# Spectrum products with real and imaginary parts on the partitions, key features summed before their product

### What is the reference?

```python
x = L0_attn_u
xn = _layernorm(x, axis=-1)
...
for n in range(ORDER):                        # ORDER = 2
    v_fft = jnp.fft.rfft(v, n=n_fft, axis=-1)
    h_fft = jnp.fft.rfft(h[n], n=n_fft, axis=-1)
    y = jnp.fft.irfft(v_fft * h_fft, n=n_fft, axis=-1)[..., :L]
    v = y * x[:, n]
...
x = x + hyena(xn) + moe0(xn)
...
k = _fm((x @ wk + bk).reshape(B, N, H, Dh))   # elu(t) + 1
kv = jnp.einsum('bnhd,bnhe->bhde', k, v)
```

### Which lines change?

The turn is now the stationary operand and the 512 columns the moving one, so that the spectrum comes out with its real parts on partitions 0 to 63, its imaginary parts on 64 to 127, and the transform's columns along the free axis. The products are three operations of DVE (one on 128 partitions, two on 64 that read one half and write the other) and one sum on GpSimd; their result is already what `rows_back` takes as its weights, so `turn_y` and `turned_y` go. The filter's real parts are copied by ScalarE and doubled onto the other half by four DMA transfers (`filter_half`); its imaginary parts are copied by DVE twice, once negated, into 16 tiles, of which eight lie over X. X is therefore loaded again, behind the first convolution's products, and GpSimd adds the output bias to it at the head of the second convolution's products instead of ahead of the first's. The fill of zeros waits for the four transfers. In the second layer DVE adds the two parts of the key features, and one product takes their sum where two took the parts.

```diff
@@ -243,6 +242,9 @@
         W1S = view(small + 4 * D, FH, parts=EMB)
         W2S = view(small + 4 * D + FH, 2 * D, parts=FH + 1)
         WOUT = view(small + 6 * D + FH, D)
+        HIM = [view(at, CH) for at in (*range(rX, rX + 8 * CH, CH), rY + 7 * CH, small, rH + 16 * CH, rF + 8 * CH,
+                                       *range(s0, s0 + 4 * CH, CH))]
+        assert len(HIM) == NJ and T * D == 8 * CH and s0 + 4 * CH <= rI + 6528 and 2 * 2 * D == CH
 
         SCO, COR, RNK, WGT3 = (view(s0 + 8 * P + NI * 8 * n, NI, 8) for n in range(4))
...
@@ -630,6 +633,7 @@
             sp.wait_ge(res_out, T)
             sp.dma_start(MI, dft_i).then_inc(ld_dft, 16)
             sp.wait_ge(fill_set, 4)
+            sp.wait_ge(ld_half, 16 * (NJ // 4))
             to = xrows.rearrange("(p n r) d -> p n r d", p=P, n=ZPARTS)
             for n in range(ZPARTS):
                 sp.dma_start(to[:, n], ZERO.unsqueeze(1).broadcast_to((P, XROWS // P // ZPARTS, RW)))\
@@ -640,6 +644,9 @@
                   .then_inc(st_wexp, 16)
             sp.wait_ge(st_wexp, 32)
 
+            sp.wait_ge(prod_in, NJ)
+            for n in range(4):
+                sp.dma_start(X[:, 8 * n:8 * n + 8, :], x[:, 8 * n:8 * n + 8, :]).then_inc(ld_x[n], 16)
             sp.wait_ge(gated, NI // 2)
             for dst, src in ((UP1, w_up), (WAT, w_at)):
                 sp.dma_start(dst, src).then_inc(ld_w1, 16)
...
@@ -769,25 +776,18 @@
                 pool.wait_ge(h_dec, j + 1)
                 filter_bias(nc.gpsimd, j).then_inc(h_ready[0], 1)
 
-            pool.wait_ge(s1_mm, NI)
-            pool.wait_ge(ln_xn[0], normed_by(0, NCH))
-            pool.wait_ge(ln_xn[1], normed_by(1, NCH))
-            for n in range(NCH):
-                ins = nc.gpsimd.tensor_tensor(out=X[:, TPC * n:TPC * (n + 1), :], in0=X[:, TPC * n:TPC * (n + 1), :],
-                                              in1=BOUT.unsqueeze(1).broadcast_to((P, TPC, D)), op=ALU.add)
-            ins.then_inc(bout_in, 1)
-
             for q in range(2 * NJ):
                 if q == NJ:
+                    for n in range(NCH):
+                        pool.wait_ge(ld_x[n // 2], 32)
+                        xs = X[:, TPC * n:TPC * (n + 1), :]
+                        ins = nc.gpsimd.tensor_tensor(out=xs, in0=xs, in1=BOUT.unsqueeze(1).broadcast_to((P, TPC, D)),
+                                                      op=ALU.add)
+                    ins.then_inc(bout_in, 1)
                     pool.wait_ge(gated, NI // 2)
                     nc.gpsimd.memset(WB1[:, :, :], 0.0).then_inc(pool_set, 1)
                 pool.wait_ge(prod_in, q + 1)
-                if q >= 2:
-                    pool.wait_ge(ti_mm, q - 1)
-                s = q % 2
-                nc.gpsimd.tensor_tensor(out=YS[:, s, :, 0, :], in0=T1[:, s, :, 0, :], in1=T2[:, s, :, 1, :],
-                                        op=ALU.subtract)
-                nc.gpsimd.tensor_tensor(out=YS[:, s, :, 1, :], in0=T1[:, s, :, 1, :], in1=T2[:, s, :, 0, :],
+                nc.gpsimd.tensor_tensor(out=T1[:, q % 3, :], in0=T1[:, q % 3, :], in1=T2[:, q % 2, :],
                                         op=ALU.add).then_inc(y_in, 1)
...
@@ -950,12 +950,18 @@
                     act.wait_ge(d_mm, J - 1)
                 nc.scalar.activation(ZT[:, J % 2, :], PS[J % 2], ACT.Copy).then_inc(t_in, 1)
 
-            def turned_y(q):
-
-                act.wait_ge(ti_mm, q + 1)
-                if q >= 2:
-                    act.wait_ge(di_mm, q - 1)
-                nc.scalar.activation(YT[q % 2], PS[4 + q % 2], ACT.Copy).then_inc(ti_in, 1)
+            def filter_re(j):
+
+                act.wait_ge(d_mm, j + 1)
+                if j == 0:
+                    act.wait_ge(rt_w, 2)
+                nc.scalar.activation(HRE[0:HALF_P, j, :], PS[2 + j % 2][0:HALF_P, :], ACT.Copy).then_inc(spec_re, 1)
+
+            def filter_half(n):
+
+                act.wait_ge(spec_re, 4 * (n + 1))
+                act.dma_start(HRE[HALF_P:P, 4 * n:4 * (n + 1), :], HRE[0:HALF_P, 4 * n:4 * (n + 1), :])\
+                   .then_inc(ld_half, 16)
 
...
+                    turned_z(j + 1)
+                if j and j % 4 == 0:
+                    filter_half(j // 4 - 1)
+                filter_re(j)
+            filter_half(NJ // 4 - 1)
             for c in range(2):
                 for i in range(NI):
                     spread_copy(NI * (c + 1) + i)
-                for step in range(NJ + 4):
+                for step in range(NJ + 3):
...
@@ -1332,9 +1342,12 @@
                 router0(1, step)
             for j in range(NJ):
                 dve.wait_ge(d_mm, j + 1)
-                nc.vector.tensor_copy(H[:, :, GPB * j:GPB * (j + 1), :].rearrange("p r g c -> p g r c"),
-                                      bank(2 + j % 2, GPB, 2, 4 * NI)).then_inc(spec_in, 1)
-            router0(1, 8)
+                im = PS[2 + j % 2][HALF_P:P, :]
+                nc.vector.tensor_copy(HIM[j][0:HALF_P, :], im)
+                nc.vector.tensor_scalar(out=HIM[j][HALF_P:P, :], in0=im, scalar1=-1.0, scalar2=None, op0=ALU.mult)\
+                  .then_inc(spec_in, 1)
...
@@ -1362,17 +1375,20 @@
             def spectrum_products(q):
 
                 c, j = divmod(q, NJ)
+                at = NJ // 2 * c + j % (NJ // 2)
                 dve.wait_ge(d_mm, NJ + q + 1)
                 if q == 0:
                     dve.wait_ge(spec_in, NJ)
+                    dve.wait_ge(ld_half, 16 * (NJ // 4))
                 if q >= 2:
                     dve.wait_ge(y_in, q - 1)
-                xs = bank(2 + q % 2, GPB, 2, 4 * NI)
-                first = NGR // 2 * c + GPB * j % (NGR // 2)
-                for part, dst in ((0, T1), (1, T2)):
-                    h = H[:, part, first:first + GPB, :].unsqueeze(2).broadcast_to((P, GPB, 2, 4 * NI))
-                    ins = nc.vector.tensor_tensor(out=dst[:, q % 2], in0=xs, in1=h, op=ALU.mult)
-                ins.then_inc(prod_in, 1)
+                if q >= 3:
+                    dve.wait_ge(di_mm, q - 2)
+                zs, top, low = PS[2 + q % 2], slice(0, HALF_P), slice(HALF_P, P)
+                nc.vector.tensor_tensor(out=T1[:, q % 3, :], in0=zs, in1=HRE[:, at, :], op=ALU.mult)
+                nc.vector.tensor_tensor(out=T2[top, q % 2, :], in0=zs[low, :], in1=HIM[at][low, :], op=ALU.mult)
+                nc.vector.tensor_tensor(out=T2[low, q % 2, :], in0=zs[top, :], in1=HIM[at][top, :], op=ALU.mult)\
+                  .then_inc(prod_in, 1)
 
             def gate_rows(R):
...
@@ -1596,6 +1612,12 @@
                     nc.vector.tensor_tensor(out=xs, in0=o.rearrange("p (t d) -> p t d", d=D), in1=xs, op=ALU.add)\
                       .then_inc(y_sum, 1)
 
+            def key_sum(j):
+
+                dve.wait_ge(k_exp, j + 1)
+                k = KVS[:, j % 3, :, 0:P]
+                nc.vector.tensor_tensor(out=k, in0=k, in1=KEX[:, j % 3], op=ALU.add).then_inc(k_sum, 1)
+
             def query_features(c):
...
@@ -1796,29 +1821,18 @@
                 pe.wait_ge(t_in, J + 1)
                 if 2 <= J < NJ + 2:
                     pe.wait_ge(spec_in, J - 1)
+                    pe.wait_ge(spec_re, J - 1)
                 if J >= NJ + 2:
                     pe.wait_ge(prod_in, J - NJ - 1)
-                for n in range(GPB):
-                    ins = mm(PS[2 + J % 2][:, P * n:P * (n + 1)], ZT[:, J % 2, P * n:P * (n + 1)], TURNF,
-                             start=True, stop=True)
-                ins.then_inc(d_mm, 1)
-
-            def turn_y(q):
+                mm(PS[2 + J % 2], TURNF, ZT[:, J % 2, :], start=True, stop=True).then_inc(d_mm, 1)
+
+            def rows_back(q):
 
                 pe.wait_ge(y_in, q + 1)
-                if q >= 2:
-                    pe.wait_ge(ti_in, q - 1)
-                for n in range(GPB):
-                    ins = nc.tensor.transpose(PS[4 + q % 2][:, P * n:P * (n + 1)], YGROUP[:, q % 2, n, :], IDENT)
-                ins.then_inc(ti_mm, 1)
-
-            def rows_back(q):
-
-                pe.wait_ge(ti_in, q + 1)
                 if q >= 2:
                     pe.wait_ge(w_in, q - 1)
                 for n in range(GPB):
-                    ins = mm(PS[6 + q % 2][:, P * n:P * (n + 1)], YT[q % 2][:, P * n:P * (n + 1)], TURNI,
+                    ins = mm(PS[6 + q % 2][:, P * n:P * (n + 1)], T1[:, q % 3, P * n:P * (n + 1)], TURNI,
                              start=True, stop=True)
                 ins.then_inc(di_mm, 1)
...
@@ -1987,16 +1999,14 @@
 
             def key_value_sum(i):
 
-                pe.wait_ge(k_exp, i + 1)
+                pe.wait_ge(k_sum, i + 1)
                 if i >= NCH:
                     pe.wait_ge(kv_mask, 1)
                 for h in range(2):
                     t = 2 * i + h
                     o = PS[7][:, 256 * (t // NI):256 * (t // NI) + P + 1]
-                    mm(o, KVS[:, i % 3, h, 0:P], KVS[:, i % 3, h, P:2 * P + 1], start=(t % NI == 0), stop=False,
-                       skip_group_check=True)
```

(51 more changed lines are left out.)

### What did one profiled run look like?

How to read it: one execution, slowest core, us unless ns; L and a number is a source line. 1 busy time by engine, 2 the same in 40 slices (tenths; PEclk the granted TensorE clock), 3 DMA queues, 4 the chain that set the end, 5 groups by cost and what they waited for, 6 DMA issues and landing times.

```text
span 694.3 us, 11489 instructions
## 1 busy us (share of the span) xinstructions
PE 584.5 (84%) x3698; PEld 517.1 (74%) x3698; DVE 410.0 (59%) x1090; ACT 307.9 (44%) x567; POOL 299.8 (43%) x296
## 2 busy tenths in 40 slices
PE   4999999999999999999999889888188516999760
PEld 2979989899888988888878778766177416878650
DVE  6859985054214533445478689885167416576685
ACT  5451164656335651435765466565046103363320
POOL 5700133055114551563335856855633672544350
PEclk9999999999999999999999999999679957999995
DMA  7250399999995303432222221132111211222516
GB/s 230 90 242 1 107 159 145 147 140 139 147 144 153 131 1 97 94 91 77 61 72 79 84 74 42 47 111 62 55 38 42 65 53 35 74 59 66 160 43 242
DMA packets 80321, 67.71 MB, mean 98 GB/s; under 512 B 6965, under 2 KB 73078, under 8 KB 79463
## 3 DMA queue, kind: packets, MB, share of 16 engines
q1 hardware_dynamic: 75798, 57.85, 40.9%
q0 software_dynamic: 4320, 8.92, 3.8%
q10 hardware_dynamic: 146, 0.21, 0.1%
HBM read 34.05 MB, written 32.91 MB: 96 GB/s over the span
## 4 chain that ended last, share of the span: by engine, by line
PE 54%; issue 11%; another core or an unknown queue 11%; DVE 11%; POOL 5%; ACT 5%; DMA 2%; SPq 0%; POOLq 0%; ACTq 0%; DVEq 0%
PE banks L1691 7%; PE banks L1692 7%; PE banks L1693 7%; PE banks L1802 6%; PE banks L1821 3%; PE banks L1909 3%; PE banks L1791 3%; PE banks L2062 2%; PE banks L1777 2%; PE banks L1776 2%; PE banks L1812 2%; PE banks L2047 1%; POOL arena L848 1%; DMA arena<-result_rows 1%
## 5 line engine op out<-in xcount | busy, mean ns | idle before, releaser
L833 POOL DMA_INDIRECT result_rows<-arena x71 | 68.9, 970 | 78.9 <-DVE arena L1565 59.5
L818 POOL DMA_INDIRECT expert_rows<-arena x64 | 62.3, 973 | 32.5 <-issue 17.5
L848 POOL TENSOR_TENSOR arena<-arena 128x512 f32<-128x512 f32 x32 | 42.5, 1327 | 70.9 <-DVE arena L1525 70.8
L1374 DVE TENSOR_TENSOR arena<-banks,arena 128x512 f32<-128x512 f32 x64 | 41.2, 686 | 49.8 <-PE banks L1802 49.2
L2062 PE MATMUL banks<-arena 128*128 x284 | 39.9, 285 | 32.0 <-issue 32.0
L1525 DVE TENSOR_TENSOR arena<-banks,arena 128x512 f32<-128x512 f32 x48 | 33.0, 688 | 51.1 <-PE banks L1693 34.2
L2062 PEld LDWEIGHTS banks<-arena 128*128 128x128 f32 x284 | 36.1, 199 | 33.2 <-issue 33.2
L1909 PEld LDWEIGHTS banks<-arena 128*128 128x128 f32 x384 | 49.4, 193 | 8.5 <-POOL arena L848 5.8
L1909 PE MATMUL banks<-arena 128*128 128x128 f32 x384 | 51.9, 279 | 3.8 <-POOL arena L848 3.8
L788 POOL TENSOR_TENSOR arena<-arena 128x256 f32<-128x256 f32 x32 | 23.3, 728 | 67.9 <-DVE arena L1374 67.7
L1038 ACT ACTIVATE rows_hi<-banks 128x256 fp32r<-128x256 f32 (+1 forms) x36 | 13.7, 380 | 86.5 <-remote 57.4
(11 more groups left out here) (278 smaller groups left out, 1670.0 us busy)
## 6 DMA issues: line engine op xcount, KB each, us to landing
expert_rows<-arena SPq DMA_DIRECT2D x12, 1430.0 KB, 30.1
arena<-expert_weights SPq DMA_DIRECT2D x64, 128.0 KB
arena<-expert_rows SPq DMA_DIRECT2D x71, 65.0 KB
arena<-result_rows SPq DMA_DIRECT2D x8, 512.0 KB, 6.5
arena<-in_x SPq DMA_DIRECT2D x4, 512.0 KB, 6.8
arena<-in_dft_f SPq DMA_DIRECT2D x1, 2048.0 KB, 10.6
normed_hi<-xnt_hi SPq DMA_DIRECT2D x1, 2048.0 KB, 6.3
normed_lo<-xnt_lo SPq DMA_DIRECT2D x1, 2048.0 KB, 10.8
```

The lines of the kernel that those rows point to most:

```text
L818: pool.indirect_dma_start(out=xrows, out_offset=bass.IndirectOffsetOnAxis(ap=SLOT[:, k, t:t + 1], axis=0), in_=XNF[:, t, :], in_offset=Non ...
L833: pool.indirect_dma_start(out=yrows, out_offset=bass.IndirectOffsetOnAxis(ap=DEST[:, i, n:n + 1], axis=0), in_=YB[:, i % YBUFS, n, :], in_ ...
L848: nc.gpsimd.tensor_tensor(out=AM0[slot % 2], in0=AM0[slot % 2], in1=WB0[:, m, :], op=ALU.mult).then_inc(weighted, 1)
L1374: ins = nc.vector.tensor_tensor(out=dst[:, q % 2], in0=xs, in1=h, op=ALU.mult)
```

### How fast was the old version?

| | |
|---|---|
| median of 3 runs | 693.28 us (687.64 to 696.26) |
| the profiled execution | 696.06 us, span 694.3 us, mean granted clock 0.944 |
| TensorE busy | 584.5 us (84%) |
| DVE busy | 410.0 us (59%) |
| ScalarE busy | 307.9 us (44%) |
| GpSimd busy | 299.8 us (43%) |
| chain that ended last | PE 54%, issue 11%, other 11%, DVE 11%, POOL 5%, ACT 5%, DMA 2% |

### What did the forecast say?

The prediction took TensorE to bind the convolutions. To 693 us it added 57 for the later second convolution, minus 7 for its loop, 1 for tail, 3 for keys, plus about 3 for clock: 49 more, 742 us, range 722 to 757.

### What happened to the run time?

Run time went up by 8.1%.

The changed kernel takes 746.13 us (median of 10 runs, 743.07 to 748.57), the kernel before 692.09 us (685.47 to 696.5): a ratio of 1.0814, 95% interval 1.0778 to 1.0849, so 8% slower. Both profiled executions lie some 4 us above the median of their kernel, so their difference, 54.3 us, is near that of the medians, 54.0.

A forecast was written before the change was run, and what follows sets the result against it.

The forecast's parts named there:

- The main cause: Between the convolutions: X's reload, issued at about 255 us behind the late fill and gate weights, makes all engines wait; 57 us later.
- The chain of terms: Sync engine's queue: filter spectra end at 122.4 us, fill starts about 129, X issued about 255, second convolution's first sum about 271.
- The strongest way to the other side: Sync engine's queue: the fill does not hold it, X lands in time, only savings remain, 674 us; chance of faster 0.06.
- The gain of the loops: Both convolutions' loops: each of 32 steps of 2.66 us loses `turn_y`, 0.44 us, saving 14 us.
- the tails: Ends of the convolutions' loops: some 2 us saved besides the steps' 14 us; 1 us of tail entered the sum.
- "fit": Convolution loops: DVE's three operations, about 2.0 us a step, and GpSimd's sum, 1.33, both stay under TensorE's 2.22 us.
- a clock that falls while TensorE idles: During TensorE's idle time of some 60 us before the second convolution's products: the clock falls, costing about 3 us.
- The key features: Second layer: dropping half of the key products saves TensorE about 7 us where it does not bind alone; counted as 3.
- second convolution's first sum later: Start of the second convolution's products: first sum at about 271 us instead of 214.4, 57 us later.
- its loop and tail shorter, without the clock: Second convolution: its 16 steps save 7 us and its tail 1; the first loop's gain vanishes in the wait.

### Why was the prediction right in direction and mechanism, and where its terms were off?

**The main cause was forecast, and the runs show it.** The changed kernel overwrites the residual X with the filter's spectra and loads it again. The sync engine issues that load behind a fill of zeros, which now starts 48 us later because it waits for the filter's doubled halves, and behind the stored gate weights. GpSimd, and behind it every engine, waits for X at the head of the second convolution: TensorE for 58.7 us in one piece. This is the main cause: the second convolution's first sum comes 55.8 us later than before, and the whole program 54.3. With the fill started early the kernel took 700.6 us, without the load 699.8, with both changes 688.3, against 746.1 with neither and 692.1 before. With the same load issued by ScalarE instead, while the fill ran, the kernel took 695.9 us (689.4 before, on that chip).

**The chain of terms held almost to the microsecond.** The fill was put at about 129 us (128.65 measured), the issue of X at about 255 (254.42), the second convolution's first sum at about 271 (270.22, 55.8 later than the 214.44 of before). That could be read from the kernel before: the fill held the sync engine's queue for 117.56 us there, from 80.98 on, and what stood behind it came when it was done. The strongest way to the other side, that the queue would not be held, did not happen. Part of the closeness is luck: the filter ended 1.4 us later than the 122.4 that was taken from the kernel before, and its last half landed 4.8 us behind that and not 7; the two nearly cancel.

**The gain of the loops was mis-sized: 14 us, with 2 more for the tails, were counted, and 9.8 came.** From the first transpose of the first convolution's loop to the first product behind it TensorE took 181.96 - 137.05 = 44.9 us before and 178.33 - 138.31 = 40.0 after; for the second convolution it is 44.9 and 40.0 in the kernel with early fill and X kept. The step that was mis-sized is that three operations of DVE and one sum of GpSimd "fit" under TensorE's 2.22 us a step, so that all of the 0.44 us that a step loses would be gained. DVE's timeline in the changed kernel, 141 to 176 us (L1388 to L1390 are the three products):

```profile
140.82 0.69 DVE L1388 TENSOR_TENSOR arena<-banks,arena 128x512 f32<-128x512 f32 x1 [15.34 <-PE banks L1827]
141.52 0.69 DVE L1389 TENSOR_TENSOR arena<-banks,arena 64x512 f32<-64x512 f32 x1
142.23 0.68 DVE L1390 TENSOR_TENSOR arena<-banks,arena 64x512 f32<-64x512 f32 x1
142.94 0.69 DVE L1388 TENSOR_TENSOR arena<-banks,arena 128x512 f32<-128x512 f32 x1
```

and TensorE's beside it (L1827 is the spectrum, L1835 the inverse turn, L1848 the first product behind the loop):

```profile
143.06 1.10 PE L1827 MATMUL banks<-arena 128*128 128x512 f32 x2 [0.54 <-DVE arena L1390]
144.31 1.16 PE L1835 MATMUL banks<-arena 128*128 128x128 f32 x8 [0.16 <-POOL arena L790]
...
174.37 1.16 PE L1835 MATMUL banks<-arena 128*128 128x128 f32 x8 [0.89 <-POOL arena L790]
176.49 1.16 PE L1835 MATMUL banks<-arena 128*128 128x128 f32 x8 [0.96 <-POOL arena L790]
178.33 0.70 PE L1848 MATMUL banks<-arena 128*128 128x256 f32 x2 [0.69 <-ACT arena L970]
```

A step of DVE takes 2.12 us without a gap, one of TensorE 2.19, and from 144.31 us on TensorE works without a gap until two inverse turns are left: in the middle of the loop the step fits, and TensorE still sets it. It does not fit at the ends. There TensorE waits 0.54 and 0.16 us for the first products and 0.89 and 0.96 for the last two sums, which come behind three operations of DVE each and have no other work of TensorE beside them; the kernel before waits 0.22 and 0.21 us in their place. That is 2.1 us a loop, and 16 x 0.44 = 7.0 less 2.1 are the 4.9 that came. The 2 us for the tails did not come either.

**One cost was left out: the filter's own loop.** DVE copies each imaginary part twice, and each copy of 64 partitions takes 0.69 us, as the one copy of 128 partitions did before. DVE has no gap there, so the loop's step is 1.43 us instead of 1.33, and the first convolution's loop starts at 138.31 us instead of 137.05.

**The clock cost about what was counted, but in two places, of which one was foreseen; that the sum fits is luck.** 3 us were put down for a clock that falls while TensorE idles. From 213 to 270 us, without any work of TensorE, the granted clock is 0.53. After the wait TensorE's first eight passes took 2.07 us where 1.05 is usual; from 271.50 to 275.29 it did what takes 2.19 us in the later steps, so 1.6 us were lost. A second fall, which the prediction did not have, came at the loop's end, with 2.1 us: the stretch behind the loop took 16.3 us instead of 14.1, at a granted clock of 0.53 from 305 to 312 us.

**The key features were counted as 3 us; this stays open.** From the first mixture's start to the end of the program the two profiles take 424.7 us before (from 269.58) and 424.5 after (from 324.09), so no gain shows there. But this stretch takes from 413.5 to 427.0 us in the traces of the five kernels that have the key change, and 413.1 in the kernel before with the key change alone: it varies from trace to trace by more than 3 us, so the traces cannot settle it. Over its runs the key change alone gave a ratio of 0.997, interval 0.9933 to 1.0007.

**The sum.** From trace to trace it is the whole of 748.6 - 694.3 = 54.3 us. The prediction was 5 us short, above all by a gain of the second loop that was put too high and by the keys:

| term, us | forecast | measured |
|---|---|---|
| second convolution's first sum later | 57 | 55.8 |
| its loop and tail shorter, without the clock | -7 - 1 | -5.0 |
| clock | 3 | 1.6 + 2.1 |
| keys (measured: all behind the first mixture's start) | -3 | -0.2 |
| sum | 49 | 54.3 |

### What carries over to other kernels?

When a change frees space by overwriting something that must then be loaded again, the price is not the load's own 10 us but all that stands ahead of it in the engine that issues it: read from the trace when that engine is next free, and issue the load from another one if that is late. Before a long background transfer is made to wait for a short one, check that anybody waits for the short one: here the filter's doubled halves landed later beside the fill, 9.3 us instead of 4.2, at no cost, while the wait moved the second convolution's first sum by 43 us. And when an engine's work is cut, look beyond the step in the loop's middle: at its first and last steps the chain of the other engines stands alone, and here it took back 2.1 of 7.0 us a loop.

### What did the runs show of the hardware that was not expected?

An operation of DVE cost the same on 64 partitions as on 128 here: 0.69 us for 512 fp32 columns from PSUM in both forms, so the product that was split into two halves became a second product.

TensorE's clock fell behind some loops and not behind others that ended with the same waits. At the end of the second convolution's loop the changed kernel's TensorE waits three times, 0.89 and 0.96 us for GpSimd's last two sums and 0.69 us for a copy, and the granted clock of the stretch from 305 to 312 us is 0.53, near the lower of its two levels (1.2 and 2.4 GHz); the kernel before, with `turn_y` still between the products, waits 0.21 and 0.69 us there and stays at 1.00 from 249 to 270 us. The windows of the changed kernel (stretch, length, busy us and count of PE, PEld, DVE, ACT, POOL, granted clock, DMA share, GB/s):

```profile
276.00:305.00 29.00, 27.32 (x176) 21.20 (x174) 26.36 (x39) 13.73 (x25) 16.46 (x13) 1.00 0.28 96
305.00:312.00 7.00, 6.14 (x18) 5.04 (x19) 0.38 (x1) 2.06 (x3) 3.56 (x3) 0.53 0.01 2
312.00:324.00 12.00, 12.00 (x57) 10.55 (x56) 4.46 (x7) 0.00 (x0) 0.13 (x1) 0.99 0.37 88
```

and its TensorE timeline from 305 to 325 us:

```profile
305.17 1.95 PE L1835 MATMUL banks<-arena 128*128 128x128 f32 x8 [0.96 <-POOL arena L790]
307.80 1.22 PE L1848 MATMUL banks<-arena 128*128 128x256 f32 x2 [0.69 <-ACT arena L970]
308.81 1.06 PE L1849 MATMUL banks<-arena 128*128 128x256 f32 x2
...
312.21 0.59 PE L1849 MATMUL banks<-arena 128*128 128x256 f32 x2
```

The products behind the loop take 1.06 us in place of 0.59 until 312 us; this stretch, 14.1 us before, takes 16.3. All ten loop ends of the five kernels with the new products have these three waits. In the six us that begin 2 us after the last sum's start, the granted clock is 0.50 at three of the ends (the changed kernel's second, and both of the kernel with the late fill and X not loaded again), 0.72 at one (the second with early fill and X not loaded again) and 1.00 at six; at the four ends in the two kernels with the old products it is 1.00. So the falls came only with the longer waits, but these waits do not decide it alone, and what does stays open.

The kernel with early fill and X not loaded again shows what the loops' gain comes to: its first mixture starts 6.4 us sooner than before, which is 9.8 from the two loops, less 1.7 by which its first loop starts later, less 1.7 for that fall of the clock.

A product with the turn as weights and 512 columns streamed takes 0.86 us where four products of 128 columns took 0.89: the weight loads that it saves had cost 0.03 us beside the streaming.
